# Expert blocks of a routed feed-forward layer worked in pairs instead of singly

## The edit

Silu, product and result copy handle two blocks an instruction; gate and up results lie in three PSUM slots of two banks each, transposes in one bank and down results in another. The lag of the down matmuls behind the gate matmuls is two pairs. TensorE transposes one pair before its first gate matmuls, the second behind them. The rings are longer (12 loaded blocks, 8 weight slots), and the hardware loops are written out.

```diff
 NB = NT + E - 1
 NBL = NB + 1
 BU = 8
-PAIRS = BU // 2
 LOADS = NBL // BU
-GR = 4
+NPAIR = NBL // 2
+XR = 12
+YR = 8
+TR = 16
 WR = 8
-FETCH = 3
-TURNS = 4
-TURN_AHEAD = 2
-BEHIND = 2
+GUR = 3
+EHR = 4
+XTR = 4
+FIRST = 2
 DUMMY = E * CAP
 PADS_SP = 5
...
-        xs = sb("xs", [P, BU, ROW])
-        token = sb("token", [P, BU], I32)
-        xsT = sb("xsT", [P, TURNS, 2, P])
-        eg = sb("eg", [P, GR, H])
-        eh = sb("eh", [P, WR, H])
-        wgu = sb("wgu", [P, GR, 2 * H])
+        xs = sb("xs", [P, XR, ROW])
+        token = sb("token", [P, TR], I32)
+        xsT = sb("xsT", [P, XTR, 2, P])
+        eg = sb("eg", [P, GUR, 2, H])
+        eh = sb("eh", [P, EHR, 2, H])
+        wgu = sb("wgu", [P, WR, 2 * H])
         wdn = sb("wdn", [P, WR, HH * C])
-        ey = sb("ey", [P, BU, C])
-        bank = [ctx.enter_context(nc.psum_tensor(f"bank{i}", [P, GC], F32)) for i in range(8)]
+        ey = sb("ey", [P, YR, C])
+        wide = [ctx.enter_context(nc.psum_tensor(f"wide{i}", [P, 2, GC], F32)) for i in range(4)]
+        bank = [wide[i // 2][:, i % 2, :] for i in range(8)]
+        gu_ps = wide[1:4]
...
+            def load_pair(f, q, rows):
+                wait_pos(sp, blk_turn, f * NPAIR + q - XR // 2 + 1)
+                wait_pos(sp, blk_tok, f * NPAIR + q - XR // 2 + 1)
+                for b in blocks_of(q):
+                    sp.dma_start(xs[:, b % XR, :], dispatched[bass.ds(rows[b % 4], P), :]).then_inc(blk_in[b % XR], 16)
...
-                def step(j, s, more=True):
-                    if s % 2 == 0:
-                        pool.wait_ge(blk_tok, f * (NBL // 2) + j * PAIRS + s // 2 + 1)
-                        stand(pool)
-                    pool.wait_ge(blk_y, f * NB + j * BU + s + 1)
-                    stand(pool)
-                    nc.gpsimd.indirect_dma_start(
-                        returned[:, :], bass.IndirectOffsetOnAxis(token[:, s:s + 1], 0),
-                        ey[:, s, :], None, bounds_check=last_token, oob_is_err=False).then_inc(blk_out[s], 16)
-                with_blocks(pool, step)
+                for q in range(NPAIR):
+                    pool.wait_ge(blk_tok, f * NPAIR + q + 1)
+                    pool.wait_ge(blk_y, f * NPAIR + q + 1)
+                    for b in blocks_of(q):
+                        nc.gpsimd.indirect_dma_start(
+                            returned[:, :], bass.IndirectOffsetOnAxis(token[:, b % TR:b % TR + 1], 0),
+                            ey[:, b % YR, :], None, bounds_check=last_token,
+                            oob_is_err=False).then_inc(blk_out[b % YR], 16)
...
+            digits = [None]
+            def copy_up(f, q):
+                for b in blocks_of(q):
+                    if b % BU == 0:
+                        digits[0] = load_digits(act, b // BU)
+                    wait_pos(act, blk_gu, f * NPAIR + (b - WR) // 2 + 1)
+                    nc.scalar.activation(wgu[:, b % WR, :], tile(gu, expert_of(digits[0], b)),
+                                         ACT.Copy).then_inc(blk_wgu, 1)
...
             def experts(f):
-                def evac_pair(j, pair):
-                    act.wait_ge(blk_turn, f * LOADS * PAIRS + j * PAIRS + pair + 1)
-                    n = j * BU + (pair + 1 - TURNS) * 2
-                    wait_pos(act, blk_gu, f * NB if is_int(n) and n < 2 else f * NB + n)
-                    nc.scalar.activation(xsT[:, pair % TURNS, :, :],
-                                         bank[pair % 2][:, 0:2 * P].rearrange("p (s c) -> p s c", s=2),
+                def evac_turned(q):
+                    n = len(blocks_of(q))
+                    act.wait_ge(blk_turn, f * NPAIR + q + 1)
+                    wait_pos(act, blk_gu, f * NPAIR + q - XTR + 1)
+                    nc.scalar.activation(xsT[:, q % XTR, 0:n, :],
+                                         bank[0][:, q % 2 * 2 * P:(q % 2 * 2 + n) * P].rearrange("p (s c) -> p s c",
+                                                                                                 s=n),
                                          ACT.Copy).then_inc(blk_xT, 1)
-                def silu(b, r):
-                    act.wait_ge(blk_gu, f * NB + b + 1)
-                    wait_pos(act, blk_mul, f * NB + b - GR + 1)
-                    nc.scalar.activation(eg[:, r, :], bank[4 + r][:, 0:H], ACT.Silu).then_inc(blk_silu, 1)
-                def step(j, s, more=True):
-                    b = j * BU + s
-                    if s == 0:
-                        digits[0] = load_digits(act, j + 1)
-                    if more:
-                        silu(b + 1, (s + 1) % GR)
-                    if not is_int(j) or b + FETCH < NB:
-                        copy_up(f, b + FETCH, (s + FETCH) % GR, expert_of(digits[0], s + FETCH))
-                    if s % 2 and pair_ahead(j, s):
-                        evac_pair(*pair_after(j, s))
-                digits = [None]
-                for pair in range(TURN_AHEAD + 1):
-                    evac_pair(0, pair)
-                silu(0, 0)
-                with_blocks(act, step)
+                def silu(q):
+                    n = len(blocks_of(q))
+                    act.wait_ge(blk_gu, f * NPAIR + q + 1)
+                    wait_pos(act, blk_mul, f * NPAIR + q - GUR + 1)
+                    nc.scalar.activation(eg[:, q % GUR, 0:n, :], gu_ps[q % GUR][:, 0:n, 0:H],
+                                         ACT.Silu).then_inc(blk_silu, 1)
+                for q in range(FIRST):
+                    evac_turned(q)
+                copy_up(f, FIRST)
+                for q in range(NPAIR):
+                    silu(q)
+                    if q + FIRST < NPAIR:
+                        evac_turned(q + FIRST)
+                    if q + FIRST + 1 < NPAIR:
+                        copy_up(f, q + FIRST + 1)
...
+            def copy_down(f, q):
+                for b in blocks_of(q):
+                    if b % BU == 0:
+                        digits[0] = load_digits(dve, b // BU)
+                    wait_pos(dve, blk_dn, f * NPAIR + (b - WR) // 2 + 1)
+                    nc.vector.tensor_copy(wdn[:, b % WR, :], tile(dn[:].rearrange("p e h c -> p e (h c)"),
+                                                                  expert_of(digits[0], b))).then_inc(blk_wdn, 1)
...
             def experts(f):
-                def tokens(j, pair):
-                    for s in (2 * pair, 2 * pair + 1):
-                        dve.wait_ge(blk_in[s], (f * LOADS + j + 1) * 16)
-                        stand(dve)
-                    for s in (2 * pair, 2 * pair + 1):
-                        wait_pos(dve, blk_out[s], (f * slot_blocks(s) + j) * 16)
-                        stand(dve)
-                    both = slice(2 * pair, 2 * pair + 2)
-                    nc.vector.tensor_copy(token[:, both], xs[:, both, C].bitcast(I32)).then_inc(blk_tok, 1)
-                def mul(b, s):
-                    dve.wait_ge(blk_silu, f * NB + b + 1)
-                    wait_pos(dve, blk_dn, f * NB + b - WR + 1)
-                    nc.vector.tensor_tensor(eh[:, s % WR, :], eg[:, s % GR, :], bank[4 + s % GR][:, H:2 * H],
-                                            ALU.mult).then_inc(blk_mul, 1)
-                def evac_y(j, s):
-                    dve.wait_ge(blk_dn, f * NB + j * BU + s + 1)
-                    wait_pos(dve, blk_out[s], 16 * (f * slot_blocks(s) + j))
-                    nc.vector.tensor_copy(ey[:, s, :], bank[2 + s % 2][:, 0:C]).then_inc(blk_y, 1)
-                def step(j, s, more=True):
-                    b = j * BU + s
-                    if s == 0:
-                        digits[0] = load_digits(dve, j + 1)
-                    if not is_int(j) or b > BEHIND:
-                        evac_y(j + (s - BEHIND - 1) // BU, (s - BEHIND - 1) % BU)
-                    if more:
-                        mul(b + 1, s + 1)
-                    if s % 2 == 1 and (not is_int(j) or b + 1 < NBL):
-                        tokens(j + (s + 1) // BU, (s + 1) % BU // 2)
-                    if not is_int(j) or b + FETCH < NB:
-                        copy_down(f, b + FETCH, (s + FETCH) % WR, expert_of(digits[0], s + FETCH))
-                digits = [None]
-                tokens(0, 0)
-                mul(0, 0)
-                with_blocks(dve, step)
-                for b in range(NB - BEHIND - 1, NB):
-                    evac_y(b // BU, b % BU)
+                def tokens(q):
+                    for b in blocks_of(q):
+                        dve.wait_ge(blk_in[b % XR], (turns(f, b, XR) + 1) * 16)
+                    at, n = 2 * q % XR, len(blocks_of(q))
+                    nc.vector.tensor_copy(token[:, 2 * q % TR:2 * q % TR + n],
+                                          xs[:, at:at + n, C].bitcast(I32)).then_inc(blk_tok, 1)
+                def mul(q):
+                    n = len(blocks_of(q))
+                    dve.wait_ge(blk_silu, f * NPAIR + q + 1)
+                    wait_pos(dve, blk_dn, f * NPAIR + q - EHR + 1)
```

(184 more changed lines are left out.)

## The program it belongs to

```python
# x: (16, 256, 128) float32; C=128, H=256, E=8 experts, 4096 tokens
def ffn(x):
    x_ = x.reshape(b * t, c)
    idx = jnp.argmax(x_ @ router.T, axis=-1)
    onehot = jax.nn.one_hot(idx, router.shape[0])
    u = jnp.einsum('bc,ehc->ebh', x_, up)
    g = jnp.einsum('bc,ehc->ebh', x_, gate)
    ye = jnp.einsum('ebh,ech->ebc', jax.nn.silu(g) * u, down)
    y = jnp.einsum('ebc,be->bc', ye, onehot)
    ys = jax.nn.silu(x_ @ w_gate_s.T) * (x_ @ w_up_s.T) @ w_down_s.T
    return (y + ys).reshape(b, t, c)
x = x + 0.5 * ffn(layernorm(x))
x = x + attn(layernorm(x))        # x + gate * circular correlation of a decayed causal sum
x = x + 0.5 * ffn(layernorm(x))
```

## The kernel as it stood

| what | value |
|---|---|
| time, median of 3 runs | 306.85 us (306.76 to 308.66) |
| profiled execution: time, span | 308.46 us, 306.7 us |
| TensorE busy | 264.9 us, 86% |
| VectorE / ScalarE / GpSimd busy | 193.3 / 160.9 / 172.9 us |
| mean granted TensorE clock | 0.924 |
| ScalarE silu of a block, 128x256 | 383 ns, x78 |
| ScalarE weight copy of a block, 128x512 | 623 ns, x78 |
| ScalarE copy of a turned pair, 128x256 | 369 ns, x40 |
| VectorE product, 128x256 | 420 ns, x78 |
| VectorE result copy, 128x128 | 283 ns, x78 |
| VectorE down weight copy, 128x256 | 300 ns, x78 |
| GpSimd scatter of a block | 976 ns, x78; 1.28 us from one to the next |

### Its profile

One profiled execution on the slowest core, in us unless ns is written; L12 is line 12 of the kernel. 1 busy time (PEld: TensorE's weight loads), 2 busy tenths in 40 slices (PEclk: granted clock), 3 DMA queues, 4 the chain that ended last, 5 costly groups with the idle time before them and its releaser, 6 DMA issues.

```text
span 306.7 us, 7644 instructions
## 1 busy us (share of the span) xinstructions
PE 264.9 (86%) x1804; PEld 218.2 (71%) x1804; DVE 193.3 (63%) x761; ACT 160.9 (52%) x375; POOL 172.9 (56%) x223
## 2 busy tenths in 40 slices
PE   6799999849999999875499889998689999999950
PEld 2457676529999999745386757674489999999540
DVE  4745756733576666537999999759416666766334
ACT  2626462234777767325499777542337777764100
POOL 5457787710665756733347888877104557667500
PEclk9769999977999999997859999999959999999976
DMA  7951111421332332127000011113312332321098
GB/s 192 360 237 43 38 47 55 133 70 46 81 95 74 96 79 65 48 74 201 2 2 28 29 36 35 46 44 117 81 37 70 85 84 76 88 82 44 20 299 247
DMA packets 35134, 27.51 MB, mean 90 GB/s; under 512 B 4983, under 2 KB 32125, under 8 KB 34848
## 3 DMA queue, kind: packets, MB, share of 16 engines
q1 hardware_dynamic: 25472, 16.12, 18.9%
q0 software_dynamic: 4544, 8.54, 8.3%
q10 hardware_dynamic: 5088, 2.50, 2.9%
HBM read 15.37 MB, written 12.68 MB: 91 GB/s over the span
## 4 chain that ended last, share of the span: by engine, by line
PE 44%; POOL 25%; issue 10%; DVE 9%; DMA 7%; SPq 2%; ACT 2%; POOLq 0%; DVEq 0%; ACTq 0%
PE bank L972 24%; POOL dispatched L394 17%; PE bank L982 11%; POOL scale_f L383 4%; PE bank L961 3%; PE bank L905 2%; DMA back<-returned 2%; DVE st_f L592 2%; DMA xs<-dispatched 2%; DMA dispatched<-xn,slot 2%; DVE xres L608 1%; DMA returned<-ey,token 1%; POOL returned L423 1%; SPq L325 1%; POOL scale_a L383 1%
## 5 line engine op out<-in xcount | busy, mean ns | idle before, releaser
L423 POOL DMA_INDIRECT returned<-ey,token x78 | 76.1, 976 | 67.5 <-DVE ey L816 47.8
L972 PE MATMUL bank<-xsT,wgu 128*128 128x128 f32 x624 | 85.7, 284 | 0.0
L972 PEld LDWEIGHTS bank<-xsT,wgu 128*128 128x128 f32 x624 | 79.4, 200 | 0.2 <-issue 0.2
L394 POOL DMA_INDIRECT dispatched<-xn,slot x64 | 63.7, 995 | 20.5 <-issue 18.6
L897 PE MATMUL bank<-xnT,gu 128*128 128x512 f32 x128 | 64.5, 631 | 2.7 <-DVE hs L640 1.9
L810 DVE TENSOR_TENSOR eh<-eg,bank 128x256 f32<-128x256 f32 x78 | 32.8, 420 | 38.3 <-ACT eg L540 27.9
L540 ACT ACTIVATE eg<-bank 128x256 f32<-128x256 f32 x78 | 29.9, 383 | 36.7 <-PE bank L972 35.6
L514 ACT ACTIVATE wgu<-gu 128x512 f32 x78 | 48.2, 623 | 0.6 <-issue 0.6
L982 PE MATMUL bank<-wdn,eh 128*128 128x128 f32 x312 | 47.4, 277 | 1.1 <-DVE ey L816 0.8
L489 ACT ACTIVATE sg<-bank 128x512 f32<-128x512 f32 x32 | 18.7, 588 | 49.8 <-PE bank L897 42.5
L905 PEld LDWEIGHTS bank<-dn,hs 128*128 128x128 f32 x256 | 33.4, 209 | 12.9 <-DVE hs L640 11.5
(11 more groups left out here) (99 smaller groups left out, 282.8 us busy)
## 6 DMA issues: line engine op xcount, KB each, us to landing
xs<-dispatched SPq DMA_DIRECT2D x80, 66.0 KB
back<-returned SPq DMA_DIRECT2D x16, 256.0 KB, 4.9
gu<-in_gu SPq DMA_DIRECT2D x1, 2048.0 KB, 10.9
out<-xres ACTq DMA_DIRECT2D x8, 256.0 KB, 3.5
returned<-ey,token POOLq DMA_INDIRECT x78, 2.2
dn<-in_dn SPq DMA_DIRECT2D x1, 1024.0 KB, 11.7
dispatched<-xn,slot POOLq DMA_INDIRECT x64
dispatched<-pads SPq DMA_DIRECT2D x11, 66.0 KB
```

The lines of the kernel that those rows point to most:

```text
L394: nc.gpsimd.indirect_dma_start(dispatched[:, :], bass.IndirectOffsetOnAxis(slot[:, i:i + 1], 0), xn[:, i, :], None, bounds_check=last_row) ...
L423: nc.gpsimd.indirect_dma_start(returned[:, :], bass.IndirectOffsetOnAxis(token[:, s:s + 1], 0), ey[:, s, :], None, bounds_check=last_token ...
L972: last = nc.tensor.matmul(bank[4 + s % GR][:, i * P:(i + 1) * P], wgu[:, s % GR, i * P:(i + 1) * P], xsT[:, s // 2 % TURNS, s % 2, :], sta ...
```

## Expected

TensorE was taken to set the expert stage's pace, 2.9 us a pair. From 306.85 us, 2.6 us were taken off for the starts and 2.3 added for the ends, giving 306.5 us, range 303.8 to 309.6.

## Measured

Change in run time: +1.4%.

The changed kernel takes 311.06 us (median of 10 runs, 309.80 to 312.38), the kernel before 306.81 us in the same comparison. The ratio is 1.0139, 95% interval 1.0105 to 1.0172: slower by 1.4%, 4.25 us, where 306.5 us was forecast with a range up to 309.6.

A forecast was written before the change was run, and what follows sets the result against it.

The forecast's parts named there:

- The body stays as it is: Expert stage, each pair's round: ScalarE's 2.2 us and VectorE's 1.9 us fit under TensorE's 2.9 us, so nothing changes.
- The forecast's way to slower: Body: chained gate, silu, product, down, copy handoffs exceed the round by 0.2 us, adding 7.6 us, 314 us; slower had 0.17.
- Seven scatters, about 8.8 us, each layer loses about 1.15 us: Layer end: seven scatters at 1.28 us follow the last gate matmul, which comes 0.45 us earlier; 1.15 us lost a layer.
- The early start keeps 0.6 and 2.0 us: Layer starts: first gate matmul needs one turned pair; up to 1.9 and 3.1 us gained, 0.6 and 2.0 kept.
- the low clock as a price: Layer starts: early gate matmuls run at the low clock, 24 in 5.39 us, giving back part of the gain.

## Looking back

### Why the prediction was wrong

**Main cause of the measured 4.25 us.** The down matmuls of a pair follow the gate matmuls of the pair two later, four blocks; in the kernel before, those of a block followed the gate matmuls of the block three later (gate and up of b+1, then down of b-2). This longer lag costs twice. In the body the round of a pair grew from 2.90 to 3.04 us; over fifteen rounds of the first layer and sixteen of the second that is 4.1 us. At the end seven scatters instead of five are left behind the last gate matmul, 1.28 us each, and that stretch grew from 7.2 to 9.8 us in both layers. With nothing but the lag cut to one pair the changed kernel took 303.25 us, 0.9831 of the kernel before, with rounds of 2.90 us and an end of 6.74 us.

**"The body stays as it is": wrong, and the largest miss.** The forecast put this term at nothing, and it measured 4.1 us. It compared each engine's work in a round (ScalarE 2.2 us, VectorE 1.9 us) with TensorE's 2.9 and found room. The work was sized well enough (24.3 and 19.1 us in twelve rounds, 2.0 and 1.6 a round); the order was not looked at. VectorE copies the down weights of pair q+3 into a ring of eight slots, and the slot is that of pair q-1. This ring was not lengthened: it had eight slots before too, and the change took only the gate and up weights from four to eight. Before, the copy for block b+3 needed down block b-5, long done when TensorE was at b-2. With the new lag TensorE runs down pair q-1 only behind gate pair q+1. VectorE works in order, so it stood about 1.45 us for it in each round and then had weight copy, product and result copy to do while TensorE's next down pair waited for the result copy. The chain down, weight copies, product, result copy, down is 3.04 us long (98.10 to 101.14 us in the first layer) and sets the round. With twelve slots for the down weights and nothing else changed the round fell to 2.90 us and the ratio to before from 1.0139 to 0.9993. The forecast's way to slower put the loss on the gate, silu, product, down, copy handoffs and 0.2 us a round; the size was near, but the link that mattered, a weight slot, was not in it.

The Trainium skill, page Perfetto Trace Analysis, section Optimization Strategy, says that the same gap repeating on the engine that should be saturated can mean too few buffers. The traces agree, 0.14 us on TensorE in each round with eight slots and none with twelve, though the large gap, 1.45 us, stands on VectorE, which is not saturated.

That the next down pair waits for the previous result copy at all is the program's choice: both lie in one PSUM bank. The Trainium skill, page PSUM — Partial Sum Buffer, section PSUM bank collisions raise a hardware error, says that two engines must not use one bank at once. No run here shows what happens then.

**"Seven scatters, about 8.8 us, each layer loses about 1.15 us": the mechanism was right, the size too small.** The gap between last gate matmul and last scatter's end was 9.79 us where it had been 7.20. The last gate matmul comes 0.45 us earlier in the order, one down block, so the loss is 9.79 - 7.20 - 0.45 = 2.1 us a layer. The forecast let the first scatter of pair 16 start near the last gate matmul. Its result copy was indeed done at 127.05, 0.1 us before that matmul's end, but GpSimd was still scattering pair 15 and began it at 128.31: the queue was missed, not the copies. With the scatters of the last two blocks left out the gap was 7.24 us and the time 304.96 us, beside 311.23 for the changed kernel on the same chip, so the queue is what the next stage waits for.

**"The early start keeps 0.6 and 2.0 us": close in sum, in part by luck.** With three pairs turned before the first gate matmul, as in the kernel before, the changed kernel took 314.86 us, a ratio 0.75% higher, 2.3 us, with intervals that touch; the layers' own stretches give 0.2 and 2.4 us. In the first layer the first gate matmul came 1.9 us sooner behind the first transpose (1.68 against 3.61), but the first sixteen ran at the low clock, 3.75 us against 3.11, and the next sixteen waited for the second pair, so that these began 6.63 us behind the first transpose against 6.78. In the second layer the forecast counted on the low clock as a price, and the clock was high: 1.3 of the 2.4 us are 2.02 against 3.34 us for the first sixteen. Without that the early start is worth about 1.1 us there.

**A gain that the forecast left out.** The hardware loops of the kernel before cost 0.2 to 0.4 us each time round. Its transposes stand 2.90 us apart but for the pairs across the loop's end:

```profile
91.43 0.38 PE L961 MATMUL bank<-ident,xs 128*128 128x128 f32 x2
94.33 0.38 PE L961 MATMUL bank<-ident,xs 128*128 128x128 f32 x2
97.60 0.38 PE L961 MATMUL bank<-ident,xs 128*128 128x128 f32 x2
...
103.40 0.38 PE L961 MATMUL bank<-ident,xs 128*128 128x128 f32 x2
106.30 0.38 PE L961 MATMUL bank<-ident,xs 128*128 128x128 f32 x2
109.53 0.38 PE L961 MATMUL bank<-ident,xs 128*128 128x128 f32 x2
```

Across the loop's end stand 3.27 and 3.23 us instead of 2.90. The second layer has three such places, 3.15, 3.12 and 3.11 us. That is 0.7 us a layer, saved when the loop is written out. The stretch with twelve slots and no loop held 325 matmuls in 36 us against 319 before. No run wrote out the loop alone, so this is read from the traces and not isolated.

The sum with the measured terms: +4.1 (body), +4.3 (ends), -2.3 (starts), -1.4 (loops) is +4.7 us, beside the measured 4.25. The agreement is looser than it looks: the terms are mostly read from single traces, and that of the starts holds 1.3 us of clock. The two profiled executions differ by 4.0 us. From the first row load to the last scatter's end the first layer grew by 3.2 us (69.07 to 72.26), and the second shrank by 0.9 (71.34 to 70.43); before the change its first 24 gate matmuls took 5.39 us, 2.7 more than at the 0.111 us apiece of the high clock. The other 1.8 us lie outside these stretches, and no run explains them.

### What to carry to other kernels

Before judging a pipeline by each engine's work per round, write down for every ring which earlier step frees its slot, and check it against the lag: a lag raised by n steps takes n steps of room from every ring that the lagging step frees, and where no room is left an in-order engine stops at the wrong place. Ask also how many items of the slowest downstream queue are left when the body ends, and count those already queued. A fully busy TensorE row does not prove its pace; count the matmuls in a fixed stretch.

### What the runs showed of the hardware

- The clock at the start of the second layer's blocks was not the same for the same work. The first sixteen gate matmuls there took 2.02 us (granted clock 1.00, the high level) in both profiled executions of the changed kernel, and 3.46 us, mostly at the low level (0.64 and 0.51 in two stretches of 2 us), in the one with twelve slots for the down weights, though TensorE did the same before them: shared down matmuls, about 1 us of idle time, two transposes. Whether it also differs between executions of one kernel no trace shows. In the first layer they ran at the low level in all of these, 3.75 us.
- Two blocks in one instruction take less than two instructions: silu of 512 elements a partition took 0.60 us against 2 x 0.383, the product 0.69 against 2 x 0.420, the result copy of 256 elements 0.42 against 2 x 0.283. None of it shortened the round below 2.90 us, since with slots enough, or with the lag of one pair, TensorE sets it.
- Scatters of blocks behind the filled ones, which write no rows, keep GpSimd as long as any other: 0.97 us, 1.28 us from one to the next. The changed kernel's DMA engines moved 53 to 62 GB/s over each of the four scatters from 128.3 to 133.4 us, and next to nothing from 134.7 to 137.2 us, where the empty ones ran.
